# A block transposition through DRAM in place of TensorE's for the second layer norm's columns

## What was changed

For tiles 2 to 14 (`turned(t)`) TensorE's `h2_transposes` and its wait are gone. VectorE transposes the centred h2 in 32x32 blocks into `tmp` (`h2_turn`), SP writes it to DRAM in four DMAs (`h2_rows_out`) and reads it back into `tmp` in one (`h2_columns_in`), ahead of `k_rows`; `h2_high` and `h2_low` read `tmp` through a view that puts 32-element runs in order. The second terms of both tables go to `turnp` (PSUM) from tile 4 on. Both deviations and both reciprocal chains, h1's of tile t and h2's of tile t-1, are made together on two columns. VectorE's and ScalarE's steps are put in another order, GpSimd's second pass loses its wait, and step 2 is written out ahead of the loop, which now has steps 3 to 12. Tiles 0, 1 and 15 keep TensorE's transposes.

```diff
-        LOOP = range(2, TILES - 4)
+        LOOP = range(3, TILES - 3)
+        def h2_columns(t):
+            if turned(t):
+                return tmp[:, :].rearrange("p (a k x) -> p k a x", a=Q, k=KC)
+            return by_rows(turnp[:, :].rearrange("p (k n) -> p k n", k=KC))
...
 SP
+            def h2_rows_out(t):
+                sp.wait_ge(h2_turned, t - 1)
+                for q in range(Q):
+                    sp.dma_start(h2_rows[:, :, q * 256:(q + 1) * 256].rearrange("g r x -> r g x"),
+                                 tmp[q * 32:(q + 1) * 32, :].rearrange("r (g x) -> r g x", g=G)).then_inc(h2_out, 16)
+            def h2_columns_in(t):
+                sp.wait_ge(h2_out, (t - 1) * 16 * Q)
+                sp.dma_start(tmp[:, :], h2_rows.rearrange("g r l -> (g r) l")).then_inc(h2_in, 16)
             def step(t, par):
                 if real(t + 3):
                     load_x(t + 3)
+                if turned(t):
+                    h2_rows_out(t)
+                    h2_columns_in(t)
                 if real(t + 1):
                     k_rows(t + 1)
...
 TensorE, step
-                pe.wait_ge(kt_turned, t + 1)
-                h2_transposes(t - 1, 1 - par)
+                if not turned(t - 1):
+                    pe.wait_ge(kt_turned, t + 1)
+                    h2_transposes(t - 1, 1 - par)
...
 ScalarE
+            def both_deviations(t, par):
+                act.wait_ge(h2_square, t)
+                act.wait_ge(h1_stat, t * 2 + 2)
+                act.activation(both_stats(1 - par, 3), both_stats(1 - par, 2), ACT.Sqrt, scale=1.0 / L,
+                               bias=col(COL_EPS)).then_inc(devs, 1)
             def h2_high(t):
-                act.wait_ge(h2t_ready, t + 1)
-                act.activation(x2_of(t)[0][:, :, :].rearrange("p k n -> p (k n)"), turnp[:, :], ACT.Copy)\
+                if turned(t):
+                    act.wait_ge(h2_in, (t - 1) * 16)
+                    act.wait_ge(ffn_ready, t)
...
+                act.activation(by_rows(x2_of(t)[0][:, :, :]), h2_columns(t), ACT.Copy)\
...
             def step(t, par):
-                act.wait_ge(ffn_ready, t - 1)
-                h2_high(t - 1)
-                k_sum(t)
-                k_deviation(t)
+                if turned(t - 1):
+                    h2_squares(t - 1, 1 - par)
+                    h2_high(t - 1)
+                    k_sum(t)
+                    k_squares(t)
+                    both_deviations(t, par)
...
                     exp_and_sin(t + 2)
+                h2_centre(t, par)
                 if real(t + 1):
                     k_high(t + 1)
-                h2_centre(t, par)
-                h2_deviation(t, par)
+                if at(t, TILES - 1):
+                    h2_deviation(t, par)
                 gated_high(t - 1)
...
 GpSimd, add_bias
-                pool.wait_ge(h2t_ready, t + 1)
-                pool.wait_ge(h2_dev, t + 1)
+                pool.wait_ge(h2_square, t + 1)
...
-                if later(t, 1) and real(t + 3):
-                    pool.wait_ge(v_chain, t * 4 + 15)
...
 VectorE
-                second = v_second if not later(t, 2) else tmp[:, :].rearrange("p (h a c) -> p h a c", h=HT, a=NA)
+                second = v_second if not later(t, 2) or later(t, 4) else tmp[:, :].rearrange("p (h a c) -> p h a c", h=HT, a=NA)
...
-                dve.tensor_tensor(b_terms(tmp), *b_factors(t, 1), ALU.mult).then_inc(b_chain, 2)
+                dve.tensor_tensor(second, *b_factors(t, 1), ALU.mult).then_inc(b_chain, 2)
...
+            def h2_turn(t, par):
+                dve.wait_ge(h2_centred, t + 1)
+                dve.transpose(tmp[:, :].rearrange("p (q k x) -> p k q x", q=Q, k=KC),
+                              h2[par][:, :].rearrange("p (k q x) -> p k q x", k=KC, q=Q)).then_inc(h2_turned, 1)
             def step(t, par):
-                h2_low(t - 1)
-                h2_reciprocal(t - 1, 1 - par)
-                if real(t + 1):
+                if turned(t - 1):
+                    if real(t + 1):
+                        decay_b(t + 1)
+                    if real(t + 2):
+                        dve.wait_ge(b_chain, (t + 1) * 3 + 1)
+                        phases(t + 2)
+                    if real(t + 1):
+                        table_b(t + 1)
+                    h2_low(t - 1)
+                    both_reciprocals(t, par)
+                else:
+                    h2_low(t - 1)
+                    h2_reciprocal(t - 1, 1 - par)
+                    decay_b(t + 1)
                     table_b(t + 1)
-                h1_reciprocal(t)
-                if real(t + 2):
+                    h1_reciprocal(t)
                     phases(t + 2)
...
                 attention_residual(t, par)
+                if real(t + 2):
+                    v_factors(t + 2)
+                if turned(t):
+                    h2_turn(t, par)
+                gates(t - 1, 1 - par)
                 if real(t + 1):
                     k_low(t + 1)
-                gates(t - 1, 1 - par)
-                if real(t + 1):
                     k_turn(t + 1)
-                if real(t + 2):
-                    v_factors(t + 2)
                 gated_low(t - 1)
```

More of the change, by code:

```diff
@@ L127, in build_vit_tower @@
         x1_raw, x1_lo = sb_twice("x1_raw", [P, L], F, "x1_lo", [P, KC, P])
-        x2_hi, x2_lo = sb("x2_hi", [P, KC, P], FR), sb("x2_lo", [P, KC, P], FR)
+        x2_hi = sb("x2_hi", [P, KC, P], FR)
+        x2_lo = sb("x2_lo", [P, KC, P], FR)
         h1 = sb("h1", [P, L])
@@ L133, in build_vit_tower @@
         hw_hi, hw_lo = sb("hw_hi", [P, P], FR), sb("hw_lo", [P, P], FR)
-        st1, st2 = sb("st1", [P, 8]), sb("st2", [P, 2, 8])
+        st = sb("st", [P, 3, 8])
+        st1, st2 = st[:, 0, :], st[:, 1:3, :]
         gate = sb("gate", [P, 2, E, E])
@@ L297, in at, with turned, transposed_count, by_rows @@
             return isinstance(t, int) and t == n
+        def turned(t):
+            return not isinstance(t, int) or 2 <= t < TILES - 1
+        def transposed_count(t):
+            return 3 if at(t, TILES - 1) else t + 1
+        def by_rows(v):
+            return v.rearrange("p k (a x) -> p k a x", a=Q)
+        def h2_columns(t):
+            if turned(t):
+                return tmp[:, :].rearrange("p (a k x) -> p k a x", a=Q, k=KC)
+            return by_rows(turnp[:, :].rearrange("p (k n) -> p k n", k=KC))
+        def both_stats(par, c):
+            return st[:, 0:2 + par:1 + par, c]
         def x2_of(t):
@@ L361, in step @@
                 store(t - 1, 1 - par)
+            step(2, 0)
             steps(sp, step)
@@ L790, in k_deviation @@
                 act.activation(junk[:, :], h1[:, :], ACT.Square, bias=st1[:, 1:2], accum_out=st1[:, 2:3]).then_inc(h1_stat, 1)
+            def k_deviation(t):
+                k_squares(t)
                 act.wait_ge(h1_stat, t * 2 + 2)
@@ L805, in step @@
             def step(t, par):
-                act.wait_ge(ffn_ready, t - 1)
-                h2_high(t - 1)
-                k_sum(t)
-                k_deviation(t)
+                if turned(t - 1):
+                    h2_squares(t - 1, 1 - par)
+                    h2_high(t - 1)
+                    k_sum(t)
+                    k_squares(t)
+                    both_deviations(t, par)
+                else:
+                    act.wait_ge(ffn_ready, t - 1)
+                    h2_high(t - 1)
+                    k_sum(t)
+                    k_deviation(t)
                 if real(t + 2):
@@ L1206, in table_v @@
                     dve.wait_ge(b_ready, t)
-                if at(t, 1):
+                if at(t, 1) or later(t, 4):
                     dve.wait_ge(kt_turned, t)
@@ L1225, in table_b @@
             def table_b(t):
-                decay_b(t)
+                second = b_terms(turnp) if later(t, 4) else b_terms(tmp)
                 dve.wait_ge(h1_in, t * 16)
@@ L1231, in table_b @@
                 dve.tensor_tensor(whole(b_sb), *b_factors(t, 0), ALU.mult)
-                dve.tensor_tensor(b_terms(tmp), *b_factors(t, 1), ALU.mult).then_inc(b_chain, 2)
+                dve.tensor_tensor(second, *b_factors(t, 1), ALU.mult).then_inc(b_chain, 2)
                 dve.wait_ge(b_chain, t * 3 + 3)
-                dve.tensor_tensor(whole(b_sb), whole(b_sb), b_terms(tmp), ALU.add).then_inc(b_ready, 1)
+                dve.tensor_tensor(whole(b_sb), second, whole(b_sb), ALU.add).then_inc(b_ready, 1)
             def k_low(t):
@@ L1247, in k_turn, with reciprocal_deviation @@
                 dve.transpose(turned_of(t).rearrange("p (g x a) -> p g a x", g=G, a=NA), kt_pairs).then_inc(kt_turned, 1)
-            def reciprocal_deviation(s, dev, s_chain, t):
-                dve.wait_ge(dev, t + 1)
+            def reciprocal_deviation(s, dev, s_chain, n, done):
+                dve.wait_ge(dev, n + 1)
                 dve.tensor_scalar(s[:, 4:5], s[:, 2:3], 1.0 / L, LN_EPS, ALU.mult, ALU.add)
                 dve.reciprocal(s[:, 5:6], s[:, 3:4]).then_inc(s_chain, 1)
```

(22 more changed lines are left out.)

34 lines of the change are left out of this document (23 added, 11 removed).

## The program it belongs to

```
W' = W * (exp(dt Lam) - 1) / (exp(dt Lam 1024) - 1) / Lam      # of each head, 64 values
h1 = Re sum_n W'[n] exp(dt Lam[n] pos)                         # pos = 0..1023
h2 = h1 + layernorm(h1) @ (w_attn * block_mask).T
y  = layernorm(h2)
g  = sparsemax(y @ w_router.T + b_router)                      # 8 experts
out = h2 + y @ w_base.T + b_base + ((y @ lora_a) * g) @ lora_b # rank 16 per expert
```

## The kernel as it stood

| | |
|---|---|
| median of 3 runs | 513.29 us (513.21 to 513.33) |
| profiled execution | 513.74 us, span 511.9 us |
| TensorE | 480.2 us, 94% |
| VectorE | 397.8 us, 78% |
| ScalarE | 262.6 us, 51% |
| GpSimd | 118.0 us, 23% |
| granted clock, mean | 0.998 |
| DMA | 40.83 MB, mean 80 GB/s |

### One profiled run, no edit

One profiled execution on the slowest core, in us unless ns is written; L12 is line 12 of the kernel. 1 busy time (PEld: TensorE's weight loads), 2 busy tenths in 40 slices (PEclk: granted clock), 3 DMA queues, 4 the chain that ended last, 5 costly groups with the idle time before them and its releaser, 6 DMA issues.

```text
span 511.9 us, 7485 instructions
## 1 busy us (share of the span) xinstructions
PE 480.2 (94%) x2475; PEld 404.1 (79%) x2475; DVE 397.8 (78%) x860; ACT 262.6 (51%) x478; POOL 118.0 (23%) x107
## 2 busy tenths in 40 slices
PE   2388889999999999999999999999999999999995
PEld 1266778788888888888888888888888888888884
DVE  6899989998988788787888887887878887753241
ACT  2779894954644646372726446463727264232200
POOL 0652885503030211203030302012030303030312
PEclk9999999999999999999999999999999999999999
DMA  8995040121212030302121121303021211213011
GB/s 290 404 331 115 6 129 38 44 91 45 86 44 84 22 106 0 101 27 82 46 82 46 45 83 25 103 0 101 27 83 47 83 41 45 79 32 94 1 41 41
DMA packets 28764, 40.83 MB, mean 80 GB/s; under 512 B 10760, under 2 KB 21192, under 8 KB 28744
## 3 DMA queue, kind: packets, MB, share of 16 engines
q1 hardware_dynamic: 28368, 40.49, 26.3%
q10 hardware_dynamic: 376, 0.10, 0.1%
HBM read 23.80 MB, written 16.78 MB: 79 GB/s over the span
## 4 chain that ended last, share of the span: by engine, by line
PE 84%; ACT 6%; DVE 4%; issue 2%; POOL 1%; DMA 1%; ACTq 0%; DVEq 0%; POOLq 0%
PE acc_b L483 37%; PE acc_a L483 31%; PE turnp L467 5%; PE small L507 4%; PE turnp L476 3%; PE small L509 1%; PE acc_b L403 1%; DMA lam_sb<-in_L_tok_Lambda 1%; ACT wa_raw L699 1%; PE acc_b L423 1%; ACT wa_hi L704 1%; ACT wb_hi L725 1%; DVE wb_lo L1141 1%; PE acc_b L447 1%; PE xps L457 1%
## 5 line engine op out<-in xcount | busy, mean ns | idle before, releaser
L1028 POOL TENSOR_TENSOR h<-h,bias 128x1024 f32<-128x1024 f32 x16 | 38.5, 2407 | 323.9 <-ACT st L778 268.3
L483 PE MATMUL acc_a<-wa_hi,x_hi 128*128 128x512 f32 x256 | 82.6, 398 | 1.6 <-issue 0.8
L483 PE MATMUL acc_b<-wb_hi,x_hi 128*128 128x512 f32 x256 | 84.0, 404 | 0.1
L483 PE MATMUL acc_b<-wb_hi,x_lo 128*128 128x512 f32 x256 | 80.5, 390 | 0.0
L483 PE MATMUL acc_b<-wb_lo,x_hi 128*128 128x512 f32 x256 | 80.5, 390 | 0.0
L483 PE MATMUL acc_a<-wa_hi,x_lo 128*128 128x512 f32 x256 | 80.4, 390 | 0.0
L483 PE MATMUL acc_a<-wa_lo,x_hi 128*128 128x512 f32 x256 | 80.4, 390 | 0.0
L797 ACT ACTIVATE x_hi<-turnp 128x1024 fp32r<-128x1024 f32 x16 | 16.4, 1025 | 79.7 <-PE turnp L476 79.7
L483 PEld LDWEIGHTS acc_b<-wb_lo,x_hi 128*128 128x128 f32 x256 | 48.1, 188 | 10.4
L483 PEld LDWEIGHTS acc_b<-wb_hi,x_lo 128*128 128x128 f32 x256 | 48.1, 188 | 10.3
L483 PEld LDWEIGHTS acc_a<-wa_hi,x_lo 128*128 128x128 f32 x256 | 48.0, 188 | 10.2
(11 more groups left out here) (202 smaller groups left out, 898.3 us busy)
## 6 DMA issues: line engine op xcount, KB each, us to landing
h<-rows_out SPq DMA_DIRECT2D x16, 512.0 KB, 3.3
out<-h SPq DMA_DIRECT2D x15, 512.0 KB
rows_out<-b_sb SPq DMA_DIRECT2D x56, 128.0 KB, 2.3
mask_raw<-in_L_attn_mask SPq DMA_DIRECT2D x8, 512.0 KB, 10.0
wa_raw<-in_L_attn_weight SPq DMA_DIRECT2D x8, 512.0 KB, 10.6
wb_raw<-in_L_ffn_W_base SPq DMA_DIRECT2D x8, 512.0 KB, 14.6
rows_out<-tmp SPq DMA_DIRECT2D x8, 128.0 KB, 2.3
xn<-in_x SPq DMA_DIRECT2D x15, 64.0 KB
```

What stands on the lines that cost most here:

```text
L483: return pe.matmul(cols, a, rows, start=first, stop=last)
L1028: pool.tensor_tensor(h2[par][:, :], h2[par][:, :], bias[:, :], ALU.add).then_inc(bias_added, 1)
```

## Measured

The kernel now needs 2.2% less time.

The changed kernel takes 501.98 us (501.49 to 502.3, 6 runs) against 513.31 us for the one before on the same chip (513.21 to 514.56, 6 runs): ratio 0.9775, interval 0.9762 to 0.9788. It is 11.3 us faster. 502.4 was forecast. The trace after is of an execution of 501.94 us; the one before took 513.74, which is 0.4 above its median, so the two spans differ by 11.8 and the medians by 11.3.

A forecast was written before the change was run, and what follows sets the result against it. TensorE, busy in every microsecond of the steady steps, was taken as the bound. 13 x 0.87 = 11.3 us saved, less a 0.4 stall, gives 10.9: 513.29 - 10.9 = 502.4 us, range 500.9 to 508.

The forecast's parts named there:

- The bound: TensorE's own list makes the step of tiles 2 to 15 and stays the bound, 27.26 us; chance 0.74.
- signs against it: TensorE waiting before K products or gated transpose, sines later than the residual every step, block transposition far from 2.2.
- The size of the term: The h2 transposes leaving TensorE's list save 0.87 us a tile, 13 x 0.87 = 11.3 us.
- Step 2: The exceptional step before the steady ones: gates done late, TensorE stalls 0.2 to 0.6 us, taken as 0.4.
- the price of the block transposition: VectorE's 128x1024 block transposition of h2 per tile: 2.2 us from K's row, bounds 1.2 and 4.4.
- the worse stride: K's block transposition, the nearest row, takes 2.21 us with an output of stride 8; cited against a dearer one.
- The late h1 that steps 3 and 4 inherit: h1 comes 2.3 and 1.4 us late there, covered by the gates' 2.6 us of slack.
- the joint chain: VectorE's two reciprocal chains of 0.83 us each become one of 1.0 on two columns, saving 0.7.
- First and second stretch: VectorE's work up to the attention residual, then to the v table's end: 1 and 1.3 us to spare.
- The 0 to 1 us of the forecast: Delay for h1 if the load back of h2's columns overlaps K's rows on SP's queue.
- The loop through h1: One turn through ScalarE, VectorE and DMA: 26.4 us against 27.26, 0.9 to spare; bound at 507.8 us, chance 0.12.
- Rival C: Slower than before, about 521 us, if one block transposition from SBUF takes over 4.0 us; chance 0.09.
- Rival D: TensorE pays the 0.87 us anyway, or columns come late for k_transposed: 513.3 us within 1; chance 0.05.

The follow-up runs named there:

- run 1: The changed kernel with eight transposes of the identity, read by nothing, put back on TensorE in steps 3 to 15: 514.63 us, ratio 1.002 to the kernel before.
- run 2: The kernel before with seven of the eight h2 transposes left out for tiles 1 to 14: 503.58 us, ratio 0.9792.
- run 5: The changed kernel with h2's block transposition given K's output view, neighbouring elements eight apart: 502.39 us in a single execution.
- run 6: The changed kernel with K's block transposition given a plain output view, its source still in PSUM: 501.47 us in a single execution.
- run 4: The changed kernel with the block transposition of h2 made four times: 524.8 us, ratio 1.0206 to the kernel before.
- run 8: The changed kernel with the second terms of both tables in SBUF, in the bias tile, the bias left out: 501.58 us, ratio 0.9771 to the kernel before.
- run 7: The changed kernel with v_factors moved back behind k_turn: 503.14 us, ratio 0.9796 to the kernel before.

## Afterwards

### Why the prediction was right, point by point

**The bound.** Right. TensorE's list was the step before and is the step after; runs 1 and 2 show it from both sides. None of the waits that the prediction named as signs against it came: from step 2 on TensorE waits neither before the K products nor before the gated transpose, and the sines end (302.8) before the residual does (303.7).

**The size of the term.** 0.87 us a tile was read off the chain; a step lost 0.91, as the first products behind the transposes had also been a little slower: a pair took 0.71 in the earlier trace rows and takes 0.61 to 0.62 now, and the 48 attention products take 10.92 us on the chain of run 1, with the transposes back, and 10.88 without. 13 x 0.04 is 0.5 us that the sum lacked.

**Step 2.** The stall of 0.4 us did not come. The step that failed is the price of the block transposition: 2.2 was taken from the nearest row, K's, and it was 1.25, near the lower bound of 1.2. The prediction named "the worse stride" and did not use it; runs 5 and 6 show that the stride is the whole difference. With 1.25 the gates of step 2 end at 121.5, before TensorE asks for them at 122.3; with 2.2 (run 5) step 2 is 27.5 us long for 27.25, a stall of 0.25. By the prediction's own words a block transposition far from 2.2 was a sign of being wrong; it came, on the side that does no harm. This and the size above, some 0.9 us in all, are the distance between the forecast loss of 10.9 and the span's of 11.8; the medians differ by 11.3, so 0.4 us of the forecast's nearness is luck: the profiled execution of the kernel before stood that much above its median. The late h1 that steps 3 and 4 inherit is there (ScalarE waits 2.6 and 0.5 us for it, 2.3 and 1.4 forecast) and does not reach TensorE.

**VectorE.** Forecast 23.8 busy, measured 22.73, for the same reason. The saving in `v_factors` came (0.77 to 0.29), the joint chain takes 1.0 as forecast. First and second stretch have the forecast form: low part of h2 ready at 9.3 (9.4 forecast), v table done at 26.2 (26.2), now with a wait of 1.18 for hw_hi inside.

**DMA.** h2's four issues took 1.77 us, and the load back was issued 3.59 behind the first, both as K's rows. The load back (landed at 313.4) overlaps K's rows (first issue at 312.41) by 1 us, and these lose nothing by it: 3.56 from there to h1's issue, against 3.64 in the earlier trace rows. The 0 to 1 us of the forecast came out as 0. h1 lands at 319.3, 0.8 of the next step, not at 2 to 3: of the 1.4 us below the earliest forecast, 0.95 is the cheaper block transposition, which moves all behind it forward, and 0.4 that it starts at 13.9 and not at 14.3.

**The loop through h1.** The mechanism is real: run 4 made it the bound and measured 28.93 against 29.3 by the prediction's own terms. Its slack was 2.1 us and not 0.9; 0.95 of that is the price of the block transposition again, the rest is the sum of the other terms, which was 0.3 to 0.4 too high. Rival C's mark, the block transposition at 4.0 us, comes out at 25.1 - 1.25 + x = 28.13, so x = 4.3.

**GpSimd.** Its passes run from 18.0 to 22.4 of the step (19.4 to 23.8 forecast) and end before the last product of the v table at 24.9. So it would not have mattered if that product had two SBUF inputs, as run 8 shows; what kept VectorE clear of them was the new place of `v_factors` (run 7).

**Not foreseen:** the table load for the sines stands behind ScalarE's wait for the b table, which now comes after the phases. It cost nothing here.

**Rival D** (the 0.87 is paid anyway) falls with run 1. The rule of the Trainium skill on transposing 128x128 ("VectorE: DVE Perf Modes", "Rules for kernel authors"), weighed in the prediction, names the cheaper place by engine time, and the trace agrees (0.87 against 1.25 us, and 7 us of DMA behind it). In this kernel the dearer place is the faster one, as run 1 shows, since TensorE is the engine without slack.

### What to carry to other kernels

When one engine is busy in every microsecond of a step, even its cheapest work is worth moving to a dearer place, provided the result is wanted late. Price the move by what leaves the full engine. Look for slack in the longest loop of waits across the engines and queues, not in one engine's idle gaps: here the gaps suggested more than 3 us and the loop had 2.1. Price a new instruction from a row with the same access pattern: a neighbour with the same opcode and a strided output was off by a factor of 1.8.

### What the runs showed of the hardware

A 128x1024 block transposition in float32 on VectorE took, on average, 1.24 to 1.25 us with an output in runs of 32 elements or more, from PSUM (run 6) and from SBUF, and 2.18 to 2.22 us with neighbouring output elements eight apart, from either (run 5 for SBUF). A VectorE product of 128x128 with two SBUF inputs that started inside a GpSimd pass took 1.65 us in place of 0.29 and ended 0.14 us after the pass; a block transposition out of PSUM beside such a pass kept its time.
